# Two attentions and an MLP in one core: three blocks become one, with each stage's start placed in the stage ahead of it

## The chip, the cores and the metric

One Trainium2 chip, one of its cores. A core has five engines that run their own instruction streams and meet only at semaphores: TensorE (PE, with its weight loads as PEld), VectorE (DVE), ScalarE (ACT), GpSimd (POOL) and SyncE (SP), which here issues nearly all DMAs. The metric is the device time of one launch in microseconds (us).

## The reference, cut to what matters

Everything is float32, batch B = 8, 256 latent rows, 512 features.

```python
# stage 1, attention 0: queries from x (256 rows), keys and values from ctx and x (512 rows), 16 heads of 32
h = concatenate([ctx, x], axis=1)
attn = softmax(where(mask, (x @ q_w + q_b) @ k.T / 32, -inf))     # per head
y_mid = (attn @ v) @ out_w + out_b + x
# stage 2, MLP: 512 -> 2048 -> 512 on 2048 tokens
y_mlp = gelu(rmsnorm(y_mid, postnorm_w) @ w1 + b1) @ w2 + b2 + x
# stage 3, attention 1: 256 channels, 512 positions, 16 heads of 16, keys and values from ctx
q, k, v = Wq @ y_mlp, Wk @ ctx, Wv @ ctx
y = Wo @ (softmax(q.T @ k / 4) @ v) + bo + y_mlp
```

## The kernel before, in words

Every product of full precision is made of three: each operand is split into a rounded part `hi` (one ACT or POOL instruction) and the rest `lo` (one DVE or POOL subtraction), and `split_product` (lines 34 to 36) issues hi·hi, hi·lo and lo·hi into one PSUM bank.

`program` calls three functions, and each opens its own `nc.Block()`, its own SBUF tiles (an `ExitStack` that frees them on leaving) and its own semaphores. So a stage starts when all engines have ended the one ahead of it, and only then issues its first load.

In each function one written-out list of steps gives the order for all engines. Every engine walks the same list and does its own part of each step, in order.

- **attention0** works in 32 units (8 batches of 4 groups of 4 heads). The steps of unit u are `ST` (transposed scores, line 333, exponentials on ACT, line 405), `AV` (values, line 353, of the unit before), `ADD` (sums over keys, line 245, half the heads on DVE and half on POOL), `AV` with x = 2 (row sums by a product with ones, line 357), `N` (reciprocal and scaling, lines 463 to 468), `S` (scores for the row maxima, lines 306 and 449), `M` (the maxima turned and sent by DMA into the key tile, lines 317, 455, 564), and, three units ahead, `Q`, `K`, `STACK` (12 DMAs that restack the heads, line 234). `OUT` (line 474) makes the result of a batch.
- **mlp** works in 4 pairs of batches, 512 tokens each. `L` loads them, `N` makes the norm (squares, sums, a square root on ACT, line 775, scaling), `T` transposes (lines 726, 779, 836). Then for f = 0 to 15: `M1 f` is 12 products, a gelu (line 784), a copy (788) and the `lo` subtraction on DVE (842); `M2 f` is 12 products into four accumulator banks. `M1` runs two ahead: M2 f, M1 f+2. The weights come in 8 chunks `W`: two loads of 512 KB, two roundings on ACT (769, 771), two subtractions on POOL (869, 872), two stage buffers.
- **attention1** works in 32 units as well (8 batches of 4 groups). Ahead of its first `ST` (line 1216) stand: weights loaded and split, x loaded and split on POOL (1331, 1333), `Q`, `K`, `V`, `SPLIT` (1342 to 1346) and `STACK` (1146), all 8 pairs of `S` for unit 0 and 5 pairs for unit 1 (line 1196, each pair read by one DVE maximum, line 1298), and `M` (1207, 1266, 1429). Two pairs of banks alternate for `S`.

Of the kernel before, what the change touches and what calls it, by code (L numbers as in the profile page):

```python
# [13 lines left out]
P = 128  # L27
BANK = 512
MASKED = -1.0e30

# [8 lines left out]
def wait_apart(eng, started, *waits):  # L39


    values = [value if isinstance(value, int) else eng.to_reg(value) for _, value in waits]
    eng.wait_ge(started, 1)
    for (sem, _), value in zip(waits, values):
        eng.wait_ge(sem, value)


def attention0(nc, psum, latents, hT, mask, w_q, w_k, w_v, w_out, b_qkv, b_out, y_mid):

# [12 lines left out]
    TURN = 2 * FT  # L66
    TURNS = B // 2
# [8 lines left out]
    with ExitStack() as ctx:  # L76
        def sb(name, shape, dt=F32):
            return ctx.enter_context(nc.sbuf_tensor("a0_" + name, shape, dt))

        def sem(name):  # L80
            return ctx.enter_context(nc.semaphore("a0_" + name))

        W_hi = sb("W_hi", [P, 4, FT, F], F32R)
        W_lo = sb("W_lo", [P, 4, FT, F], F32R)


        QKS = sb("QKS", [P, RING, HPG, QK], F32R)
        PT = sb("PT", [P, PT_HEADS, KT * LAT])
        V = sb("V", [P, 2, KT, F])
        hT_hi = sb("hT_hi", [P, FT, KEYS], F32R)  # L90
        hT_lo = sb("hT_lo", [P, FT, KEYS], F32R)
        stage = sb("stage", [P, 2, KEYS])
        OT_hi = sb("OT_hi", [P, FT, LAT], F32R)
        OT_lo = sb("OT_lo", [P, FT, LAT], F32R)
        srcA = sb("srcA", [P, QK], F32R)
        srcB = sb("srcB", [P, QK], F32R)
        srcC = sb("srcC", [P, QK], F32R)
        xb = sb("xb", [P, QT, F])
        bo = sb("bo", [P, F])
        ident = sb("ident", [P, P])  # L100
        ones = sb("ones", [P, D])
        bias = sb("bias", [P, 3, FT])
        rsum = sb("rsum", [P, LAT])
        oscaled = sb("oscaled", [P, LAT])
        mx = sb("mx", [P, QT, HPG])
        mrow = sb("mrow", [HPG, LAT], F32R)
        mask_d = nc.dram_tensor("mask_rows", (B, 1, HPG, KEYS), F32, kind="Internal").ap()


        mask_i = xb[0:B, 0, 0:KEYS - LAT].bitcast(I32)  # L110
        mask_r = bo[0:B, :]
        stagew = PT[:, :, :].rearrange("p (m s) n -> p m (s n)", m=4)

        w_loaded = [sem(f"w_loaded{m}") for m in range(4)]
        small_loaded = sem("small_loaded")
        bo_loaded = sem("bo_loaded")
        w_hi = sem("w_hi")
        w_lo = sem("w_lo")
        masked = sem("masked")
        mask_stored = sem("mask_stored")  # L120
        ident_zero = sem("ident_zero")
        ident_ready = sem("ident_ready")
        ones_ready = sem("ones_ready")
        fixed_rows = sem("fixed_rows")
        gen_filled = sem("gen_filled")
        gen_released = sem("gen_released")
        ht_loaded = [sem("ht_loaded0"), sem("ht_loaded1")]
        ht_hi = sem("ht_hi")
        ht_lo = sem("ht_lo")
        qk_hi = sem("qk_hi")  # L130
        qk_copied = sem("qk_copied")
        stack_loaded = [sem(f"stack_loaded{r}") for r in range(RING)]
        max_loaded = sem("max_loaded")

        st_filled = sem("st_filled")
        exp_done = sem("exp_done")
        av_done = sem("av_done")
        outs_done = sem("outs_done")
        half_added = sem("half_added")
        half_added_pool = sem("half_added_pool")  # L140
        added = sem("added")
        added_pool = sem("added_pool")
        recip_done = sem("recip_done")
        o_scaled = sem("o_scaled")
        o_hi = sem("o_hi")
        o_lo = sem("o_lo")
        x_loaded = [sem(f"x_loaded{t}") for t in range(QT)]
        bo_added = sem("bo_added")
        y_stored = [sem(f"y_stored{t}") for t in range(QT)]
        mask_loaded = [sem(f"mask_loaded{r}") for r in range(RING)]  # L150
        STACK = 16 * 3 * HPG

        PROLOGUE = [("HL", 0, 0), ("HL", 0, 1), ("HT", 0, 0), ("HL", 0, 2), ("HT", 0, 1), ("HL", 0, 3),
                    ("HT", 0, 2), ("HT", 0, 3), ("Q", 0, 0), ("K", 0, 0), ("STACK", 0, 0),
                    ("HL", 1, 0), ("HL", 1, 1), ("Q", 1, 0), ("K", 1, 0), ("V", 0, 0), ("V", 0, 1)]
        PROLOGUE += [("S", 0, j) for j in range(HPG)] + [("M", 0, 0), ("STACK", 1, 0)]
        PROLOGUE += [("Q", 2, 0), ("K", 2, 0), ("V", 0, 2), ("V", 0, 3), ("S", 1, 0), ("STACK", 2, 0)]

        def step(lu, first, last):

            g, b = lu % FT, lu // FT
            units = TURN if last else 2 * TURN
            project = lu + AHEAD < units
            more = not (last and b == 1)
            out = []
            for j in range(HPG):
                out += [("ST", lu, j)]
                if not (first and lu == 0):
                    out += [("AV", lu - 1, x) for x in ((0,), (1,), (), (2,))[j]]
                if j < 2 and g == 1 and not (first and b == 0):  # L170
                    out += [("OUT", b - 1, j)]
                if j == 3 and lu + 1 < units:
                    out += [("M", lu + 1, 0)]
                if j == 3 and g == 0 and more:
                    out += [("HT", b + 1, 0), ("HT", b + 1, 1), ("HL", b + 1, 2), ("HL", b + 1, 3)]
                u, part = lu + 1 + (j + 1) // HPG, (j + 1) % HPG
                if u < units:
                    out += [("S", u, part)]
                out += [("ADD", lu - 1, 0)] * (j == 1 and not (first and lu == 0))
                out += [("Q", lu + AHEAD, 0)] * (j == 1 and project)  # L180
                out += [("K", lu + AHEAD, 0)] * (j == 2 and project)
            out += [("N", lu - 1, 0)] * (not (first and lu == 0))
            out += [("STACK", lu + AHEAD, 0)] * project
            if g == 0:
                out += [("HT", b + 1, 2), ("HT", b + 1, 3)] * more
            out += [("V", b + 1, n) for n in ((), (0,), (1, 2), (3,))[g]] * more
            if g == 1:
                out += [("HL", b + 2, 0), ("HL", b + 2, 1)] * (not last)
            if g == 2:
                out += [("XL", b, 0), ("XL", b, 1)]  # L190
            if g == 3:
                out += [("XB", b, 0), ("XB", b, 1)]
            return out

        USES = {"S": QT, "Q": 1, "K": 1, "M": 1, "V": 1, "OUT": 1}
# [732 lines left out]

# [568 lines left out]
```

## Time and profile before

| | |
|---|---|
| time, median of 3 runs | 1556.58 us (1555.94 to 1557.32) |
| the profiled execution, its own time | 1556.16 us |
| its span, first to last instruction | 1554.3 us |
| TensorE busy (matmul), share of the span | 1351.0 us, 87% |
| VectorE, ScalarE, GpSimd busy | 59%, 42%, 38% |
| mean granted TensorE clock | 0.932 of full |
| moved by DMA | 134.58 MB, mean 87 GB/s |

The span lies inside the run's own time, 1.9 us shorter. Busy shares are averages over three stages that have different limits, so what matters for an edit at a border is read at that border. A granted clock of 0.5 is the level of 1.2 GHz, 1.0 that of 2.4 GHz.

### The profile page before, as it was taken

Reading aid. Unit: us, or ns where it says so; the run is one execution under the profiler, and the core shown is the slowest. Engines: PE = TensorE matmul, PEld = TensorE weight load, DVE = VectorE, ACT = ScalarE, POOL = GpSimd, SP = SyncE. Lnnn points to the kernel's source line nnn. Section 1 sums busy time; section 2 is a strip of 40 time slices with the busy share of each in tenths; the row PEclk is TensorE's granted clock in tenths of the full one; section 3 lists DMA queues with packets and bytes.
Section 4 is the critical chain, followed back from the end, with each engine's and each line's share of the span. In section 5 each row is a group of like instructions: output and inputs, shape, how many; then the busy total and the mean of one; then the engine's idle time right before and its main releaser. Section 6 shows DMA issues by size and latency. Waiting matters only on the chain. (4 is left out here: it accounts for less than half of the span.)

```text
span 1554.3 us, 20676 instructions
## 1 busy us (share of the span) xinstructions
PE 1351.0 (87%) x7712; PEld 889.0 (57%) x7712; DVE 913.1 (59%) x1144; ACT 649.5 (42%) x1174; POOL 583.4 (38%) x576
## 2 busy tenths in 40 slices
PE   5898989989898974399999999956999998999983
PEld 3676766667676752287888888842444443444331
DVE  5487878787787866313232321146777766777750
ACT  3233334333333322244333322213776766677771
POOL 3143434333443424254100101043467646657533
PEclk9899999999999977599999999976999999999996
DMA  5433433343333320430202001027464565554421
GB/s 188 106 91 89 113 97 89 103 112 94 99 96 90 90 62 14 155 135 28 82 1 82 0 4 51 0 86 130 68 130 112 95 128 111 88 136 84 105 64 56
DMA packets 71475, 134.58 MB, mean 87 GB/s; under 512 B 17944, under 2 KB 23456, under 8 KB 71376
## 3 DMA queue, kind: packets, MB, share of 16 engines
q1 hardware_dynamic: 62864, 123.15, 32.4%
q0 software_dynamic: 8224, 9.52, 2.2%
q8 instruction: 62, 1.02, 0.3%
q10 hardware_dynamic: 288, 0.59, 0.1%
q14 instruction: 37, 0.30, 0.1%
HBM read 56.65 MB, written 13.21 MB: 45 GB/s over the span
## 5 line engine op out<-in xcount | busy, mean ns | idle before, releaser
L1298 DVE TENSOR_REDUCE a_mx<-ps 128x2 f32<-128x1024 f32 x256 | 308.7, 1222 | 108.8 <-PE ps L1196 108.8
L1260 ACT ACTIVATE a_PT<-ps 128x512 f32<-128x512 f32 x512 | 272.5, 595 | 106.5 <-PE ps L1216 106.2
L245 POOL TENSOR_TENSOR a_PT<-a_PT 128x256 f32<-128x256 f32 (+1 forms) x128 | 148.8, 1191 | 294.0 <-PE ps L353 294.0
L1216 PE MATMUL ps<-a_QKS 49*128 49x512 f32 x512 | 197.7, 462 | 21.1 <-DMA a_QKS<-a_mrow 12.4
L1196 PE MATMUL ps<-a_QKS 48*128 48x512 f32 x512 | 197.9, 480 | 16.4 <-DMA a_QKS<-a_srcM 12.1
L842 DVE TENSOR_TENSOR m_g_lo<-m_g,m_g_hi 128x512 fp32r<-128x512 f32 x64 | 46.8, 731 | 265.5 <-ACT m_g_hi L788 265.0
L1216 PEld LDWEIGHTS ps<-a_QKS 49*128 49x128 f32 x512 | 82.7, 189 | 181.2 <-ACT a_PT L1260 120.5
L449 DVE TENSOR_REDUCE a_mx<-ps 128x1 f32<-128x512 f32 x256 | 163.3, 679 | 31.6 <-PE ps L306 31.2
L405 ACT ACTIVATE a_PT<-ps 128x512 f32<-128x512 f32 x256 | 137.7, 593 | 75.9 <-PE ps L333 74.2
L1226 PE MATMUL ps<-a_PT,a_V 128*32 128x512 f32 x1024 | 138.9, 615 | 0.2 <-ACT a_PT L1260 0.2
L784 ACT ACTIVATE m_g<-ps,m_b_col 128x512 f32<-128x512 f32 x64 | 44.1, 689 | 222.8 <-PE ps L36 222.7
L245 DVE TENSOR_TENSOR a_PT<-a_PT 128x256 f32<-128x256 f32 (+1 forms) x128 | 117.6, 977 | 6.5 <-PE ps L353 6.5
L394 ACT ACTIVATE a_srcA<-ps,a_bias 128x256 fp32r<-128x256 f32 x64 | 37.0, 582 | 176.4 <-PE ps L36 89.9
L333 PE MATMUL ps<-a_QKS 98*128 98x256 f32 x512 | 86.4, 292 | 21.0 <-DMA a_QKS<-a_mrow 18.4
L34 PE MATMUL ps<-m_nT_hi,m_W_hi 128*128 128x512 f32 x256 | 101.0, 395 | 2.5 <-DVE m_nT_lo L836 1.6
L34 PE MATMUL ps<-a_hT_hi,a_W_hi 128*128 128x256 f32 (+1 forms) x256 | 87.9, 343 | 17.4 <-DVE a_hT_lo L434 17.2
L34 PE MATMUL ps<-m_W_hi,m_g_hi 128*128 128x512 f32 x256 | 100.5, 392 | 2.4 <-DVE m_g_lo L842 2.4
L35 PE MATMUL ps<-m_nT_lo,m_W_hi 128*128 128x512 f32 x256 | 100.4, 392 | 0.0
L36 PE MATMUL ps<-m_nT_hi,m_W_lo 128*128 128x512 f32 x256 | 100.4, 392 | 0.0
L36 PE MATMUL ps<-m_W_hi,m_g_lo 128*128 128x512 f32 x256 | 99.7, 389 | 0.0
L35 PE MATMUL ps<-m_W_lo,m_g_hi 128*128 128x512 f32 x256 | 99.6, 389 | 0.0
L333 PEld LDWEIGHTS ps<-a_QKS 98*128 98x128 f32 x512 | 78.6, 196 | 35.1 <-DMA a_QKS<-a_mrow 23.4
(139 smaller groups left out, 2614.0 us busy)
## 6 DMA issues: line engine op xcount, KB each, us to landing
a_QKS<-a_srcM SPq DMA_DIRECT2D x128, 128.0 KB, 5.1
a_QKS<-a_srcA SPq DMA_DIRECT2D x126, 96.0 KB, 2.1
a_QKS<-a_srcB SPq DMA_DIRECT2D x126, 96.0 KB, 2.2
a_QKS<-a_srcC SPq DMA_DIRECT2D x126, 96.0 KB, 2.2
a_stage<-hT SPq DMA_DIRECT2D x32, 256.0 KB, 3.0
m_stage<-w SPq DMA_DIRECT2D x16, 512.0 KB, 4.6
a_QKS<-a_srcA SPq DMA_DIRECT2D x64, 128.0 KB, 4.4
a_recips<-recips_rows POOLq DMA_DIRECT2D x32, 256.0 KB, 3.8
```

What stands on the lines that cost most here:

```text
L34: pe.matmul(out, w_hi, m_hi, start=first, stop=False)
L35: pe.matmul(out, w_hi, m_lo, start=False, stop=False)
L36: return pe.matmul(out, w_lo, m_hi, start=False, stop=last)
L245: eng.tensor_tensor(PT[:, head, 0:n], PT[:, head, 0:n], PT[:, head, n:2 * n], ALU.add).then_inc(step_sem, 1)
L333: mm = pe.matmul(psum[:, p % ST_BANKS, k * LAT:(k + 1) * LAT], QKS[0:98, slot, x, LAT + kt * P:LAT + (kt + 1) * P], QKS[0:98, slot, x, 0:L ...
L405: act.activation(PT[:, h % PT_HEADS, half * BANK:(half + 1) * BANK], psum[:, p % ST_BANKS, :], ACT.Exp, scale=SCALE).then_inc(exp_done, 1)
L449: dve.tensor_reduce(mx[:, q, x:x + 1], psum[:, GEN[(n + q) % len(GEN)], :], AX_X, ALU.max).then_inc(gen_released, 1)
L1196: mm = pe.matmul(psum[:, bank + x % 2, :], QKS[rows, slot, pair, q * P:(q + 1) * P], QKS[rows, slot, pair, L:2 * L], start=True, stop=True)
L1216: pe.matmul(psum[:, bank, :], QKS[rows, slot, pair, L + kt * P:L + (kt + 1) * P], QKS[rows, slot, pair, 0:L], start=True, stop=True).then_ ...
L1226: mm = pe.matmul(psum[j * ROWS:(j + 1) * ROWS, OBANK, :], V[:, b % 2, 2 * x + g // 2, g % 2, j, :], PT[:, x, j, :], start=(x == 0), stop=( ...
L1260: act.activation(PT[:, kt, 2 * a + pair, :], psum[:, c.piece % ST_BANKS, :], ACT.Exp, scale=SCALE).then_inc(ring_done, 1)
L1298: dve.tensor_reduce(mx[:, v % 2, q, pair:pair + 3:2], psum[:, bank:bank + 2, :], AX_X, ALU.max).then_inc(gen_released, 1)
```

## The change

All three stages become one block. Each stage function no longer runs anything: it returns five functions (one for each engine) and its steps in parts. `plan` writes one order of all steps, and every engine walks it.

```diff
+def plan(first, first_parts, middle, last, last_parts):
+    out = [(first, part) for part in first_parts[:30]]
...
+    m(("C", 0, 0), ("L", 0, 0), ("WL", 0, 0))
+    out.append((first, first_parts[30]))
+    m(("W", 0, 0), ("WL", 0, 1), ("N", 0, 0))
+    out.append((first, first_parts[31]))
+    m(("W", 0, 1), ("WL", 0, 2), ("N", 0, 1), ("ROOT", 0, 0))
+    out.append((first, first_parts[32]))
+    av0, av1, add, av2, norm, out0, out1 = [[s] for s in first_parts[33]]
+    out.append((first, av0 + av1 + add))
+    m(*[("T", 0, x) for x in range(4)], ("W", 0, 2), ("M1", 0, 0))
+    out.append((first, av2 + norm))
+    m(("M1", 0, 1), ("M1", 0, 2), ("M1", 0, 3))
+    m(("WL", 0, 3))
+    out.append((first, out0 + out1))
+    EARLY = 4
+    HOOKS = {(1, 0): ["load x"], (2, 0): ["split x"], (4, 0): ["load w"], (6, 0): ["split w", "fixed 0"],
+             (7, 0): ["project"], (8, 0): ["fixed 1"], (12, 0): ["ones"]}
+    e = 0
+    for f in (10, 11, 12, 13):
+        for where in range(3):
+            HOOKS.setdefault((f, where), []).append(f"early {e}")
+            e += 1
+    HOOKS[14, 0] = ["early 12"]
+    HOOKS[14, 2] = ["project 1", "values 0", "max"]
+    HOOKS[15, 0] = ["values 1", "zeros"]
+    HOOKS[15, 2] = ["next x"]
+    for p in range(4):
+        for f in range(16):
+            z(*HOOKS.get((f, 0), []) * (p == 3))
...
+            z(*HOOKS.get((f, 1), []) * (p == 3))
+            m(("M2", p, f))
+            z(*HOOKS.get((f, 2), []) * (p == 3))
+            if f + 2 < 16 and not (p == 0 and f + 2 < EARLY):
+                m(("M1", p, f + 2))
...
+    # attention1, TensorE and VectorE, the thirteen early pairs of S (two banks, 0 and 1)
+            if kind == "SE":
+                e = EARLY.index((v, x))
...
+                if e == 0:
+                    pe.wait_ge(ring_done, 2)
                 else:
+                    pe.wait_ge(early_read, e)
...
+                dve.wait_ge(early_filled, e + 1)
+                dve.tensor_reduce(mx[:, v % 2, x // PAIRS, x % PAIRS:x % PAIRS + 3:2],
+                                  psum[:, EARLY_BANK:EARLY_BANK + 2, :], AX_X, ALU.max).then_inc(early_read, 1)
```

`first_parts[30]` to `[32]` are the steps of units 29 to 31 of attention 0, `[33]` its end. In the last MLP pair (p = 3) the hooks place steps of attention 1: "project" is Q, K, SPLIT and both STACKs of units 0 and 1; "project 1" Q, K and SPLIT of the next two; "values" are `VE`, the products V of batch 0, copied out by ACT instead of DVE; "max" is M of unit 0 and a STACK.

The other parts of the diff serve this. Tiles lie at addresses written out by hand, so that a tile of the next stage takes the place of one already read, behind a wait on that stage's semaphore: weight chunk 1 of the MLP waits for the scores of unit 29, chunk 3 for unit 31, and the last quarter of attention 1's exponentials waits for the MLP's last stores (`before.y_stored`), as they write over the tile that these read. The MLP's banks are renumbered (M1 in 2 and 3, transposes in 0 and 1, accumulators in 5, 4, 6, 7). `N` is cut in two: the sums, and `ROOT` from the square root on. Loads of weight chunks (`WL`) are steps apart from their splits (`W`). One identity tile serves all stages, and the helper `wait_apart`, with its additional wait on a semaphore `started`, goes.

## Rows read from the trace of the kernel before

**Rows 1.** The page, part 1: busy us and share of the span.

```profile
PE 1351.0 (87%) x7712; PEld 889.0 (57%) x7712; DVE 913.1 (59%) x1144; ACT 649.5 (42%) x1174; POOL 583.4 (38%) x576
```

**Rows 2.** Windows: stretch, length, busy us by engine, PEclk, DMA share, GB/s.

```profile
593.70:628.60 34.90, 19.57 (x120) 11.50 (x120) 16.14 (x18) 5.72 (x11) 12.78 (x10) 0.70 0.07 23
628.60:657.60 29.00, 3.91 (x16) 3.00 (x16) 14.07 (x19) 7.04 (x9) 5.14 (x4) 0.55 0.49 164
657.60:1018.70 361.10, 357.71 (x1584) 294.37 (x1584) 88.16 (x134) 113.88 (x164) 56.84 (x30) 0.99 0.13 44
1018.70:1071.60 52.90, 22.20 (x78) 13.49 (x79) 26.59 (x26) 5.36 (x9) 26.35 (x21) 0.62 0.49 116
```

**Rows 3.** Timeline, attention 0's end and MLP's start: start, us, engine, line, idle before.

```profile
594.58 1.08 ACT L405 ACTIVATE a_PT<-ps 128x512 f32<-128x512 f32 x2
...
598.87 4.64 DVE L245 TENSOR_TENSOR a_PT<-a_PT 128x512 f32<-128x512 f32 x4 [3.74 <-PE ps L353]
...
616.71 1.08 PE L357 MATMUL ps<-a_PT,a_ones 128*32 128x256 f32 x8 [5.42 <-POOL a_PT L245]
...
628.17 0.39 PE L36 MATMUL ps<-a_W_hi,a_OT_lo 128*128 128x512 f32 x1
...
631.86 0.33 SPq L886 DMA_DIRECT2D m_b_col<-b  x1
...
640.32 1.22 DVE L807 TENSOR_TENSOR m_square<-m_xt 128x1024 f32<-128x1024 f32 x1 [11.03 <-DMA m_xt<-y_mid]
...
653.30 1.61 DVE L836 SCALAR_TENSOR_TENSOR m_nT_lo<-ps,m_norm_col,m_nT_hi 128x512 fp32r<-128x512 f32 x2 [1.95 <-ACT m_nT_hi L779]
...
657.64 0.79 PE L34 MATMUL ps<-m_nT_hi,m_W_hi 128*128 128x512 f32 x1 [1.57 <-DVE m_nT_lo L836]
...
665.36 0.39 PE L34 MATMUL ps<-m_W_hi,m_g_hi 128*128 128x512 f32 x1
```

**Rows 4.** Timeline, MLP's end and attention 1's start.

```profile
1018.27 0.39 PE L36 MATMUL ps<-m_W_hi,m_g_lo 128*128 128x512 f32 x1
...
1047.26 0.65 SPq L1146 DMA_DIRECT2D a_QKS<-a_srcA  x1
...
1055.65 1.22 PE L1196 MATMUL ps<-a_QKS 48*128 48x512 f32 x4 [9.25 <-DMA a_QKS<-a_srcM]
...
1067.40 1.31 SPq L1429 DMA_DIRECT2D a_QKS<-a_mrow  x2
...
1071.61 0.62 PE L1216 MATMUL ps<-a_QKS 49*128 49x512 f32 x1
```

**Rows 5.** Timeline inside the last MLP pair: gelu, copy, subtraction, next gelu.

```profile
1002.37 0.69 ACT L784 ACTIVATE m_g<-ps,m_b_col 128x512 f32<-128x512 f32 x1 [4.09 <-PE ps L36]
...
1003.10 0.63 ACT L788 ACTIVATE m_g_hi<-m_g 128x512 fp32r<-128x512 f32 x1
...
1003.76 0.69 DVE L842 TENSOR_TENSOR m_g_lo<-m_g,m_g_hi 128x512 fp32r<-128x512 f32 x1 [4.75 <-ACT m_g_hi L788]
...
1007.81 0.69 ACT L784 ACTIVATE m_g<-ps,m_b_col 128x512 f32<-128x512 f32 x1 [4.09 <-PE ps L36]
```

**Rows 6.** Groups of instructions: count, busy us, mean ns; the last is a DMA row.

```profile
L1298 DVE TENSOR_REDUCE a_mx<-ps 128x2 f32<-128x1024 f32 x256 | 308.7, 1222 | 108.8 <-PE ps L1196 108.8
...
L769 ACT ACTIVATE m_W_hi<-m_stage 128x1024 fp32r<-128x1024 f32 x8 | 8.4, 1048 | 22.6 <-DMA m_stage<-w 22.6
...
L775 ACT ACT_TABLE_LOAD x4 | 5.1, 1283 | 0.1
...
L869 POOL TENSOR_TENSOR m_W_lo<-m_stage,m_W_hi 128x1024 fp32r<-128x1024 f32 x8 | 19.8, 2476 | 51.7 <-ACT m_W_hi L769 51.7
...
a_stage<-ctx SPq DMA_DIRECT2D x8, 512.0 KB, 6.0
```

**Rows 7.** Windows behind one wait of PE and around another, columns as in Rows 2.

```profile
485.00:491.60 6.60, 4.42 (x23) 2.75 (x24) 5.00 (x7) 2.52 (x5) 0.00 (x0) 0.50 0.71 199
708.50:711.00 2.50, 0.65 (x4) 0.23 (x3) 2.19 (x5) 2.42 (x5) 0.00 (x0) 1.00 1.00 363
```

**Rows 8.** Waits of PE between 478 and 492: total, times, longest us.

```profile
PE ps L333 <- DMA a_QKS<-a_mrow: 1.9, 1, 1.9
```

More of the change, by code:

```diff
@@ new lines, in step @@
+    def step(u):
+        g, b = u % FT, u // FT
+        project = u + AHEAD < UNITS
+        more = b + 1 < B
+        out = []
+        for j in range(HPG):
+            out += [("ST", u, j)]
+            if u > 0:
+                out += [("AV", u - 1, x) for x in ((0,), (1,), (), (2,))[j]]
+            if j < 2 and g == 1 and b > 0:
+                out += [("OUT", b - 1, j)]
+            if j == 3 and u + 1 < UNITS:
+                out += [("M", u + 1, 0)]
+            if j == 3 and g == 0 and more:
+                out += [("HT", b + 1, 0), ("HT", b + 1, 1), ("HL", b + 1, 2), ("HL", b + 1, 3)]
+            v, part = u + 1 + (j + 1) // HPG, (j + 1) % HPG
+            if v < UNITS:
+                out += [("S", v, part)]
+            out += [("ADD", u - 1, 0)] * (j == 1 and u > 0)
+            out += [("Q", u + AHEAD, 0)] * (j == 1 and project)
+            out += [("K", u + AHEAD, 0)] * (j == 2 and project)
+        out += [("N", u - 1, 0)] * (u > 0)
+        out += [("STACK", u + AHEAD, 0)] * project
+        if g == 0:
+            out += [("HT", b + 1, 2), ("HT", b + 1, 3)] * more
+        out += [("V", b + 1, n) for n in ((), (0,), (1, 2), (3,))[g]] * more
+        if g == 1:
+            out += [("HL", b + 2, 0), ("HL", b + 2, 1)] * (b + 2 < B)
+        if g == 2:
+            out += [("XL", b, 0), ("XL", b, 1)]
+        if g == 3:
+            out += [("XB", b, 0), ("XB", b, 1)]
+        return out
@@ new lines, in attention0 @@
+    USES = {"S": QT, "Q": 1, "K": 1, "M": 1, "V": 1, "OUT": 1}
+    END = [("AV", UNITS - 1, 0), ("AV", UNITS - 1, 1), ("ADD", UNITS - 1, 0), ("AV", UNITS - 1, 2),
+           ("N", UNITS - 1, 0), ("OUT", B - 1, 0), ("OUT", B - 1, 1)]
+    use_of, parts, n = {}, [], 0
+    for items in [START] + [step(u) for u in range(UNITS)] + [END]:
+        part = []
+        for item in items:
+            part.append((*item, n))
+            use_of[item] = n
+            n += USES.get(item[0], 0)
+        parts.append(part)
@@ new lines, in attention0, with load_stack, add_up @@
+    ALL_USES = n
+    def load_stack(eng, u, heads):
+        for j in heads:
+            rows = slice(j * D, (j + 1) * D)
+            for r, src in enumerate((srcA, srcB, srcC)):
+                eng.dma_start(QKS[r * D:(r + 1) * D, u % RING, j, :].bitcast(F32),
+                              src[rows, :].bitcast(F32)).then_inc(stack_loaded[u % RING], 16)
+    def add_up(eng, u, heads, half, done):
+        for step_sem, before, width in ((half, None, 2 * LAT), (done, half, LAT)):
+            for k, j in enumerate(heads):
+                head = (HPG * u + j) % PT_HEADS
+                if before is not None:
+                    eng.wait_ge(before, 2 * u + k + 1)
+                eng.tensor_tensor(PT[:, head, 0:width], PT[:, head, 0:width], PT[:, head, width:2 * width],
+                                  ALU.add).then_inc(step_sem, 1)
@@ new lines, in attention0 @@
+    done = A0Done(projected=(gen_filled, use_of["K", UNITS - 1, 0] + 1),
+                  stacked=(stack_loaded[(UNITS - 1) % RING], UNITS // RING * STACK),
+                  slots=[(st_filled, PIECES * (UNITS - RING + s + 1)) for s in range(RING)],
+                  pt_free=[(av_done, UNITS - 1), (av_done, UNITS)],
+                  v_even=(outs_done, UNITS - FT),
+                  out_read=(gen_filled, use_of["OUT", B - 1, 1] + 1),
+                  y_stored=y_stored, exps=(exp_done, PIECES * UNITS), recips=(o_lo, UNITS),
+                  gens=(gen_released, ALL_USES))
@@ L607, in mlp @@
+    return Stage(tensor, scalar, vector, gpsimd, sync), parts, done
+MlpDone = namedtuple("MlpDone", "turned w_split m2_done m2_before acc_read acc_filled gelu_done y_stored m1_filled")
+def mlp(nc, ctx, psum, ident, before, y_mid, latents, w1, w2, b1, b2, norm_w, y_out):
     B, LAT, F = latents.shape
@@ new lines, in attention1 @@
+    STACK = 16 * 3 * 2
+    EARLY = [(0, i) for i in range(NST // 2)] + [(1, i) for i in range(AHEAD // 2)]
+    HEAD = {"load x": [("XL", 0, 0)],
+            "split x": [("X", 0, 0), ("X", 0, 1)],
+            "load w": [("WL", 0, 0)],
+            "split w": [("W", m, 0) for m in range(4)],
+            "fixed 0": [("FIX", 0, 0), ("FIX", 1, 0)],
+            "project": [("Q", 0, 0), ("K", 0, 0), ("SPLIT", 0, 0), ("STACK", 0, 0), ("STACK", 0, 1)],
+            "fixed 1": [("FIX", 2, 0), ("FIX", 3, 0)],
+            "ones": [("ONES", 0, 0)]}
@@ new lines, in attention1 @@
+    END = [("AV", UNITS - 1, KT - 1), ("OC", UNITS // 2 - 2, 0), ("R", UNITS // 2 - 1, 0), ("RL", B - 1, 0),
+           ("SC", UNITS // 2 - 1, 0), ("OH", UNITS // 2 - 1, 0), ("OC", UNITS // 2 - 1, 0),
+           ("OUT", B - 1, 0), ("OUT", B - 1, 1)]
+    parts, last_s, ends = {}, {}, {}
+    use, piece = 0, 0
+    for name, items in [*HEAD.items(), *((u, step(u)) for u in range(UNITS)), ("end", END)]:
+        part = []
+        for kind, v, x in items:
+            end = None
+            if kind == "AV":
+                end = ends[v, HPG * (x + 1) - 1]
+            if kind == "STACK":
+                end = ends.get((2 * v + x - RING, NST - 1))
+            if kind == "M":
+                end = last_s.get((v, NST - 1))
+            part.append((kind, v, x, Marks(use, piece), end))
+            use += kind in ("V", "OUT") or (kind == "S" and x % 2 == 1)
+            piece += kind in ("ST", "M", "Q", "K", "VE")
+            if kind == "ST":
+                ends[v, x] = piece
+            if kind == "S":
+                last_s[v, x] = use
+        parts[name] = part
```

2261 lines of the change are left out of this document (1056 added, 1205 removed), and 3 rows, old and new, of the table START.

## The prediction

> **What bounds the kernel now.** I read the page first, then windows cut at the borders of the stages, then the timeline at both borders, and last groups of instructions for durations.
>
> PE is busy for 1351 of 1554.3 us [rows 1], so it bounds the kernel wherever the stages run. The windows [rows 2] show where it does not. In the MLP (657.6 to 1018.7) PE is busy 357.7 of 361.1 us. Three stretches are thin: the tail of attention 0 (34.9 us, PE 19.6), the border to the MLP (29.0 us, PE 3.9) and the border to attention 1 (52.9 us, PE 22.2, most of it at the clock of 1.2 GHz). Everything the change can win lies in these 116.8 us; inside the stages it leaves PE's products as they are.
>
> At the first border attention 0's last product ends at 628.56 and the MLP's first starts at 657.64 [rows 3]. Between them the block changes (first DMA of the new one at 631.86), the tokens load, the norm is made (square at 640.32), and four transposes follow. At the second border the last MLP product ends at 1018.66 and the first ST of attention 1 starts at 1071.61 [rows 4]. In between a chain runs of loads, splits, Q and K, restacking (first issue 1047.26, first S 1055.65, so 8.4 us), thirteen S pairs and the maxima.
>
> **First border, part by part.** The MLP's start moves into units 29 to 31 and the end. On PE it needs no new instruction. The others carry more, ahead of the attention's own work in their order.
>
> *Unit 30.* ACT rounds chunk 0 (two instructions, 2.1 us [rows 6]), DVE squares and sums (1.22 for the square [rows 3], the sum taken as equal, 2.4 us), POOL subtracts twice (5.0 us [rows 6]). PE can run three ST banks ahead of ACT, and POOL and DVE stand idle in this unit too, so most of it is covered. I take 1 us on the path (bounds 0 and the 2.4 of DVE).
>
> *Unit 31* is dearer. Its exponentials start at 594.58, right after ACT's part of N, and ADD at 598.87 after a wait of DVE for 3.74 us [rows 3]. Now ACT first rounds chunk 1 (2.1) and then stands at the square root until DVE has its sums. DVE was free at 598.87 - 3.74 = 595.1 (596.1 with the 1 us above), takes 2.4 us and, with POOL subtracting at the same time, say 1 to 1.5 more, so near 600. After the tiny root comes the table load for the exponentials, 1.3 us [rows 6]: they start near 601.6, 7 us late. AV of unit 30 stands behind the first of them in PE's order (three banks), so it ends near 604.4, and DVE's rest of the norm (five tiny instructions and four scalings of 512 columns, estimated at 3 us) ends there too. ADD starts at 604.5 for 598.87: 5.6 us late in all. Bounds: 2.3 (DVE alone, 3.74 us of cover used up against 2.4 + 3.0 and some hand-over) and 9 (all of ACT's 7 us plus contention).
>
> The Trainium skill ("ScalarE: Activation LUTs", What ACT_TABLE_LOAD costs) says that each switch of table set costs 2.66 us, a load of 1.28 us plus a drain of about 1.38 us. The load agrees with the row [rows 6]; with the drain twice in unit 31 the sum would lose up to 2.8 us more.
>
> *The end.* POOL, not DVE, released the row sums at 616.71 [rows 3], so DVE's last ADD ended before; I take 616.1. T 0 and T 1 fit under it; what then remains of T is the chain that took from 653.30 to 657.64, 4.3 us [rows 3]. M1 0 runs at the low clock as before: 5.0 us, since M1 0 and 1 took the 7.7 from 657.64 to 665.36 [rows 3] and a warm one takes 2.7 (half of the 5.44 between two gelus [rows 5]). Then row sums (0.8), M1 1 to 3 (8.2), under which DVE and ACT do N, OUT twice (5.4), and DVE's read of it (0.8). The sum from 616.1 is 24.5: M2 0 starts at 640.6, and with the 5.6 at 646.2. Before, it started at 665.36 [rows 3] with only M1 0 and 1 done; two M1 are worth 5.4, so the like moment was 670.8. **The first border gives 24.6 us** (bounds 20 and 28, from the bounds of unit 31).
>
> **Second border.** The old stretch is 52.95 us [rows 4]. What the new order puts in line on PE instead:
> - Q and K of units 0 and 1, and of the next two: 24 products of 512 columns, 5.4 us at 0.227 (5.44 us for 24, from the gelus at 1002.37 and 1007.81 [rows 5]).
> - V: 24 products of 256 columns, estimated at half, 2.9 us. Transposes of M: 0.5 us.
> - Thirteen S pairs, 0.3 to 0.45 us each: 5 us.
> - The waits inside these pairs. There is one pair of banks, so a pair waits until DVE has read the last one. At f = 10 to 13, "early" pairs stand at (f,0) and (f,1) directly behind M1 f+1. DVE must first do that M1's subtraction, which ends 2.1 us after the gelu starts (1002.37 to 1004.45 [rows 5]), then the maximum, 1.22 us [rows 6]. So the second pair starts some 3.3 us after the first could have, with PE idle for about 3.2 us. The pair at (f,2) has M2 before it and M1 behind it and hides. Four times 3.2 is 12.8, and 0.4 at f = 14: 13.2 us.
> - First ST: max leaves PE behind V and is followed by V and M2 15 (4.2 us). The old way from the DMA issue at 1067.40 to ST was at most 4.2 us [rows 4], so 0.5 us remains.
>
> That is 27.5 us, so 25.5 us are won before three effects. First, clock. The granted clock was 0.50, the level of 1.2 GHz, from 485.0 to 491.6, with a wait of PE for 1.9 us in that stretch of attention 0, and it stayed at 1.00 over a wait of some 2 us in the MLP, PE busy 0.65 of 2.5 us [rows 7, 8]. So about 2 us goes either way; mine are 3.2 us and come every 9 us. If a drop of 6.6 us follows each, dense products lose 3.3 us, four times 13; if none, 0. I take 10 us, since the drop is the likelier. Second, before, ST began at the low clock; now it will be warm: 2 us back. Third, the DMA queue. STACK of unit 2 (8.4 us to the first S, as above), two loads of x (6.0 us landing [rows 6]) and the MLP's last stores go out in this order on SP, and the last quarter of unit 0's exponentials waits for those stores. 8.4 and 6.0 from about the end of M2 15 are 14 us, while exponential 12 of 16 is due at about 11 (a unit takes 15 us, 1554.3 - 1071.6 over 32): 2 us on PE (bounds 0 and 5). **The second border gives 15.5 us** (bounds 8 and 28).
>
> The rest is costed at nothing. Loads and splits of x and weights in pair 3 lie on SP, POOL and ACT, where M1's gelu and copy take 1.4 us of every 5.44 [rows 5]; if one g_lo were late for it, PE would wait as it did behind 708.5, some 2 us once [rows 7]. The restacking started at f = 7 (ready by 8 + 8.4 us after it, f = 10 comes after 19). Gone `started` waits have no row; PE never issued one, so 0, at most 1 us won.
>
> **Sum.** 24.6 + 15.5 = 40.1. The profiled execution's own time is 1556.16 us (its span 1554.3 and 1.9 around it), 0.4 below the median; 1556.16 - 40.1 = 1516.1, against the median 1516.5. I predict 1516.
>
> **Rivals.**
> - *The clock stays up in pair 3*: [rows 7] has one wait of some 2 us without a drop. 10 us more are won: 1506.
> - *The tail of attention 0 pays more*: the norm and the root hold ACT and DVE for 9 us and not 5.6, and the stores are late by 5 and not 2: 1522.
> - *Switching functions costs ACT more than its load*: a switch of table that took as long again as its load of 1.28 us [rows 6] would hold the exponentials of unit 31 for 2.6 us more, at the root and back: 1519. The row has only 0.1 us of idle ahead of four loads, which speaks against it. This is the drain of "ScalarE: Activation LUTs" in the Trainium skill, quoted above.
> - *The first border's work is not early at all*: chunk 0 or the tokens come late behind SP's new waits (SP first waits for the last STACK to land), and only the change of block, 628.56 to 631.86 [rows 3], 3.3 us, goes. Then 1556.2 - 3.3 - 15.5 = 1537. Against it: the tokens are needed only in unit 30, a whole unit after their load is placed.
> - *Slower*: the clock falls in pair 3 and stays down. PE's 87 us of pair 3 (16 times 5.44) at 1.2 GHz take 87 more, so 1516 + 87 - 10 = 1593. It decides against the change from about 50 us of products at the low level. The MLP's 361 us ran at 0.99 [rows 2], which speaks against it.
>
> **Chances.** Forecast 1511 to 1521: 0.45. Clock stays up (around 1506): 0.22. Tail and stores pay more (around 1522): 0.15. Switching costs more: 0.05. Not early: 0.07. Clock stays down: 0.03. A measurement of this kernel can tell 0.2% (3.1 us) from no change; within it 0.01, and mishaps below or above the cases 0.02. The range 1500 to 1531 leaves out the two last rivals. Faster 0.95, same 0.01, slower 0.04.
>
> **What would show it.** M2 0 should start near 641 to 650 in the new trace with M1 3 behind it. First exponential of unit 31 5 to 8 us after ACT's N. In pair 3 four waits of PE near 3.2 us, released by the DVE maximum, and clock drops after them. ST of unit 0 within 2 us of the last M2. If the maxima do not wait behind g_lo, or PE's windows there stay at 1.00, the time is near 1506; if W chunks are late, PE idles ahead of M1 0.

## Result, and the profile of the changed kernel

The changed kernel takes 1516.99 us (median of 4 runs, 1512.15 to 1518.9) beside 1556.95 us for the kernel before, measured with it: ratio 0.974, 95% interval 0.971 to 0.976. The forecast was 1516. The profiled execution took 1517.32 us, its span is 1515.5. The total fits better than its parts: one step that I had costed at 2 us cost 10.3 us and a stretch at the low clock, and other terms made up for it.

The page, busy time by engine (answers to [rows 1]), and windows of the stretches (columns of [rows 2]):

```profile
PE 1350.8 (89%) x7712; PEld 888.1 (59%) x7712; DVE 903.4 (60%) x1136; ACT 651.7 (43%) x1179; POOL 587.0 (39%) x576
```

```profile
596.00:622.70 26.70, 12.85 (x82) 7.48 (x82) 19.26 (x25) 9.60 (x16) 15.41 (x12) 0.56 0.15 52
622.70:643.40 20.70, 19.84 (x81) 15.17 (x81) 6.74 (x9) 9.94 (x14) 8.56 (x4) 0.87 0.03 13
643.40:964.70 321.30, 319.06 (x1427) 263.67 (x1428) 82.82 (x125) 99.08 (x145) 58.72 (x37) 1.00 0.19 58
964.70:1011.90 47.20, 35.70 (x124) 23.70 (x122) 17.11 (x16) 5.55 (x9) 3.52 (x1) 0.86 0.04 5
1011.90:1026.00 14.10, 12.99 (x72) 10.29 (x70) 5.72 (x7) 5.90 (x12) 5.95 (x6) 1.00 0.08 16
1026.00:1060.00 34.00, 23.48 (x135) 10.54 (x136) 16.45 (x16) 16.74 (x33) 11.82 (x9) 0.80 0.53 135
```

PE's busy time is the same to 0.2 us; idle time was removed, and nothing else. The border to the MLP is dense from 622.7 on. What is thin now: the tail of attention 0 up to 622.7, the stretch of the early pairs (964.7 to 1011.9), and the first units of attention 1.

Timeline of the first border (answers to [rows 3]):

```profile
592.88 1.22 DVE L653 TENSOR_TENSOR m_square<-m_xt 128x1024 f32<-128x1024 f32 x1
...
594.36 1.28 ACT L624 ACT_TABLE_LOAD   x1
596.27 2.33 POOL L706 TENSOR_TENSOR m_W_lo<-m_stage,m_W_hi 128x1024 fp32r<-128x1024 f32 x1
596.38 0.20 ACT L624 ACTIVATE m_root<-m_mean 128x4 f32<-128x4 f32 x1 [0.73 <-DVE m_mean L658]
596.60 1.28 ACT L331 ACT_TABLE_LOAD   x1
596.83 1.80 DVE L663 TENSOR_TENSOR m_corr<-m_mean,m_r 128x4 f32<-128x4 f32 x1
597.89 2.08 ACT L331 ACTIVATE a_PT<-ps 128x512 f32<-128x512 f32 x4
...
601.27 4.65 DVE L196 TENSOR_TENSOR a_PT<-a_PT 128x512 f32<-128x512 f32 x4 [0.33 <-PE ps L281]
...
619.19 1.97 PE L577 MATMUL ps<-ident,m_xt 128*128 128x128 f32 x8 [4.11 <-DVE m_nT_lo L681]
622.73 0.79 PE L25 MATMUL ps<-m_nT_hi,m_W_hi 128*128 128x512 f32 x1 [1.56 <-DVE m_nT_lo L681]
...
643.39 0.47 PE L25 MATMUL ps<-m_W_hi,m_g_hi 128*128 128x512 f32 x1 [0.83 <-issue]
```

M1 0 starts at 622.73 for 657.64, M2 0 at 643.39 with four M1 done, for 665.36 with two.

Timeline of the second border (answers to [rows 4] and, for the two lines of ACT and DVE, to [rows 5]): two early pairs, then the first ST, then the place that I missed.

```profile
965.04 0.49 PE L1015 MATMUL ps<-a_QKS 48*128 48x512 f32 x2
965.15 0.69 ACT L637 ACTIVATE m_g<-ps,m_b_col 128x512 f32<-128x512 f32 x1 [4.08 <-PE ps L27]
966.53 0.69 DVE L689 TENSOR_TENSOR m_g_lo<-m_g,m_g_hi 128x512 fp32r<-128x512 f32 x1 [4.74 <-ACT m_g_hi L642]
967.14 1.22 DVE L1127 TENSOR_REDUCE a_mx<-ps 128x2 f32<-128x1024 f32 x1
968.41 0.50 PE L1015 MATMUL ps<-a_QKS 48*128 48x512 f32 x2 [2.88 <-DVE a_mx L1127]
...
1023.22 0.61 SPq L957 DMA_DIRECT2D a_QKS<-a_srcA  x1
1023.94 0.50 PE L1045 MATMUL ps<-a_QKS 49*128 49x512 f32 x1
...
1027.48 0.52 SPq L1234 DMA_DIRECT2D a_stage<-y_mlp  x1
1028.03 0.69 SPq L1234 DMA_DIRECT2D a_stage<-ctx  x1
...
1034.33 1.04 POOL L1161 CAST a_X_hi<-a_stage 128x1024 fp32r<-128x1024 f32 x1 [9.41 <-DMA a_stage<-ctx]
1035.44 2.34 POOL L1163 TENSOR_TENSOR a_X_lo<-a_stage,a_X_hi 128x1024 fp32r<-128x1024 f32 x1
...
1037.84 0.79 PE L25 MATMUL ps<-a_X_hi,a_W_hi 128*128 128x512 f32 x1 [10.27 <-POOL a_X_lo L1163]
```

The first ST now follows the last M2 with no wait. But some 4 us later PE reaches Q of batch 1, which the new order of unit 0 has at i = 5, and stands for 10.27 us: POOL splits batch 1's x only at 1034.33, since its loads left SP at 1027.48, behind the restacking of unit 2.

Windows of PE's clock (columns of [rows 2]) in the low stretches of the second border, the dense one between, and the stretch of the long wait:

```profile
969.40:972.60 3.20, 3.20 (x9) 2.42 (x8) 0.78 (x1) 0.00 (x0) 0.00 (x0) 0.50 0.00 0
972.80:979.40 6.60, 4.49 (x19) 2.73 (x17) 2.34 (x3) 1.32 (x2) 0.00 (x0) 1.00 0.00 0
979.60:986.20 6.60, 6.04 (x14) 4.08 (x14) 1.73 (x2) 0.00 (x0) 0.00 (x0) 0.50 0.00 0
993.30:996.50 3.20, 3.20 (x9) 2.18 (x10) 1.23 (x1) 0.00 (x0) 0.00 (x0) 0.50 0.00 0
1000.00:1027.00 27.00, 22.97 (x113) 16.63 (x111) 10.39 (x12) 8.51 (x16) 5.95 (x6) 1.00 0.08 17
1027.50:1040.90 13.40, 3.13 (x10) 2.03 (x10) 1.47 (x2) 1.03 (x3) 6.42 (x4) 0.50 1.00 239
```

**How traces are compared.** In attention 0 the same code reaches the reciprocal of unit 28 at 573.3 to 577.8 us in the thirteen traces, mostly by where the clock falls (573.32 in the changed kernel's profile, 576.18 before). So each trace is read from there. The table gives the distance to M2 0, from M2 0 to the first ST, and from there to the span's end.

| kernel | to M2 0 | M2 0 to ST | ST to end |
|---|---|---|---|
| before (M2 0 with two M1 done) | 89.2 | 406.3 | 482.7 |
| changed | 70.1 | 380.6 | 491.6 |
| e1, x of batch 1 early | 70.4 | 377.5 | 478.8 |
| e2, pairs apart | 70.0 | 373.2 | 492.1 |
| e3, root late | 67.4 | 379.3 | 486.3 |
| e6, all three | 67.7 | 374.9 | 477.3 |
| e7, pairs spread | 67.7 | 366.6 | 481.6 |
| e11, ADD late | 68.7 | 366.6 | 476.9 |
| e4, first border undone | 99.7 | 381.5 | 492.4 |
| e5, second undone, one pair of banks | 70.0 | 416.3 | 487.2 |
| e8, both undone, one pair of banks | 99.7 | 414.3 | 490.2 |
| e9, second undone as before | 70.1 | 394.5 | 478.5 |
| e10, both undone as before | 97.8 | 394.1 | 481.1 |

The first column repeats within 0.4 us where the code up to there is the same, but for e10, which runs e4's code up to M2 0 and is 2.0 us shorter. The second moves by up to 4 us between kernels that differ in it only by when x is loaded (377.5 in e1, 381.5 in e4), and the last by up to 6 (486.3 in e3, 492.4 in e4), with the places where the clock falls. e4's trace as a whole took 1551.93 us, 10 more than the median of its runs.

The runs were made in three sessions after the first, each with the kernel before beside them: it took 1555.96 us there for e1, e2, e3 and e6, 1559.12 for e4, e5, e7 and e8, and 1559.31 for e9, e10 and e11. So a difference between runs of two sessions is uncertain by about 3 us more than the times alone show. Where this matters the ratios to the kernel before of the same session are given as well.

### The profile page after: what moved, and what is told of

Same layout as the page of the kernel before. It is cut to its first block, busy times and chain, and to the rows that moved or that the text cites. A ratio compares the mean times of both kernels' runs of the same rounds, so it can differ in the third digit from the quotient of the medians.

```text
span 1515.5 us, 20278 instructions
## 1 busy us (share of the span) xinstructions
PE 1350.8 (89%) x7712; PEld 888.1 (59%) x7712; DVE 903.4 (60%) x1136; ACT 651.7 (43%) x1179; POOL 587.0 (39%) x576
## 4 chain that ended last, share of the span: by engine, by line
PE 55%; DVE 21%; DMA 8%; POOL 6%; issue 4%; ACT 3%; SPq 3%; ACTq 0%; POOLq 0%; DVEq 0%
PE ps L25 12%; PE ps L26 11%; PE ps L27 11%; DVE a_PT L196 6%; DVE a_mx L370 5%; PE ps L1045 5%; PE ps L281 5%; PE ps L1056 4%; PE ps L242 2%; DVE a_rsum L385 2%; PE ps L261 2%; DMA a_flat<-sums_rows 2%; DMA a_QKS<-a_mrow 1%; SPq L186 1%; POOL a_O L1212 1%
## 5 line engine op out<-in xcount | busy, mean ns | idle before, releaser
L1138 DVE TENSOR_REDUCE a_mx<-ps 128x2 f32<-128x1024 f32 x243 | 293.6, 1221 | 103.1 <-PE ps L1026 103.0
L1026 PE MATMUL ps<-a_QKS 48*128 48x512 f32 x486 | 188.0, 464 | 4.2 <-DMA a_QKS<-a_srcM 3.6
L25 PE MATMUL ps<-a_hT_hi,a_W_hi 128*128 128x256 f32 (+1 forms) x256 | 88.0, 344 | 17.3 <-DVE a_hT_lo L356 17.1
```

The source lines that it names most:

```text
L25: pe.matmul(out, w_hi, m_hi, start=first, stop=False)
L1026: mm = pe.matmul(psum[:, bank + x % 2, :], QKS[rows, slot, pair, q * P:(q + 1) * P], QKS[rows, slot, pair, L:2 * L], start=True, stop=True)
L1138: dve.tensor_reduce(mx[:, v % 2, q, pair:pair + 3:2], psum[:, bank:bank + 2, :], AX_X, ALU.max).then_inc(gen_released, 1)
```

## Experiments

**e1: where the 10.3 us come from.**

```diff
-    HEAD["values 1"] = [("VE", 0, 1), ("XL", 1, 0)]
+    HEAD["load x 1"] = [("XL", 1, 0)]
+    HEAD["values 1"] = [("VE", 0, 1)]
-             (7, 0): ["project"], (8, 0): ["fixed 1"], (12, 0): ["ones"]}
+             (7, 0): ["project"], (8, 0): ["fixed 1", "load x 1"], (12, 0): ["ones"]}
```

> Only the loads of batch 1's x move, from behind the restacking of unit 2 to f = 8 of pair 3. Theory (the loads stand on SP behind the restacking's wait for the splits, so POOL's splits and Q of batch 1 come late): they issue some 65 us earlier, the 10.3 us that PE waited ahead of Q of batch 1 in unit 0 goes, and with it the 13.7 us at the 1.2 GHz level that followed; 8 to 12 us come off, 1505 to 1509. Rival 1 (the last stores of the MLP, or the exponentials' wait for them, are what is late): a wait of some 8 us stays in unit 0 and under 2 us come off, 1515 to 1517. Rival 2 (POOL is late with its splits whatever the loads do, since they stand behind the split of Q and K): a wait of 3 to 6 us stays, 1509 to 1513.

1504.65 us (1502.91 to 1506.37), 12.3 below the changed kernel (11 by the ratios, 0.9665 and 0.9736) and just below the theory's band. Its timeline has the loads at 965.35 and PE at Q of batch 1 with a wait that ACT ends:

```profile
965.35 0.51 SPq L1235 DMA_DIRECT2D a_stage<-y_mlp  x1
...
1025.49 1.05 POOL L1162 CAST a_X_hi<-a_stage 128x1024 fp32r<-128x1024 f32 x1
...
1029.04 0.79 PE L25 MATMUL ps<-a_X_hi,a_W_hi 128*128 128x512 f32 x1 [0.94 <-ACT a_PT L1104]
```

The MLP's last stores go out at 1027.79 (1028.77 in the changed kernel), and no exponential waits for them. Both rivals fall; the loads' place on SP is the cause. Of the 13.7 us at the low level behind the long wait 6.8 are left (1028.0 to 1034.8), so not all of it hung on that wait. The last column says the same, and doesn't rest on a single trace: it is 486.3 to 492.4 in the four kernels in which only these loads are late (changed, e2, e3, e4) and 476.9 to 481.6 in the four that load x at f = 8 (e1, e6, e7, e11), 12 us apart on average.

**e2: the waits inside the pairs.** `for where in range(3)` becomes `for where in (0, 2, 2)`.

> Only the middle one of the three early S pairs of f = 10 to 13 moves, from ahead of M2 to behind it. Theory (PE waits 2.88 us at each because the pair before it is read only after the last M1's subtraction): two pairs behind M2 then wait only for one maximum, about 1 us; four times 1.9 us go, 1509, and if the waits were what let the clock fall for 13.6 us in pair 3, up to 6.8 us more, 1503. Rival 1 (the wait is the exchange of the pair of banks itself, wherever the pairs stand): four waits of about 2.9 us move behind M2, 1516 to 1518. Rival 2 (the clock falls for another reason than these waits): the waits go and the low stretches stay, 1509 to 1511.

1508.96 us (1503.75 to 1516.92), 8.0 below the changed kernel (6 by the ratios). The second column falls by 7.4 (380.6 to 373.2). Each of the four waits is 1.32 to 1.41 us instead of 2.88, 6.1 us in all; I had said about 1. The clock still falls behind three of them, and no longer than 3.4 us at a time:

```profile
970.45 0.50 PE L1015 MATMUL ps<-a_QKS 48*128 48x512 f32 x2 [1.32 <-DVE a_mx L1127]
```

```profile
979.80:983.00 3.20, 3.20 (x9) 2.53 (x8) 0.97 (x1) 0.00 (x0) 1.03 (x1) 0.50 0.00 0
990.10:993.30 3.20, 3.20 (x9) 2.55 (x8) 0.92 (x1) 0.00 (x0) 0.00 (x0) 0.50 0.00 0
1000.30:1003.50 3.20, 3.20 (x9) 2.49 (x8) 0.89 (x1) 0.00 (x0) 0.00 (x0) 0.50 0.00 0
```

So the theory of the waits holds, and that of the clock is left open here: shorter waits did not spare it.

**e3: the root out of the way of unit 31.** The line `("ROOT", 0, 0)` moves from ahead of `first_parts[32]` to behind it.

> Only the square root and the scaling of tokens of pair 0 move, from ahead of unit 31 to behind it; the sums of squares stay. Theory (unit 31 starts 5.3 us late because ACT stands at the root and then loads a table, and DVE does the root's small operations ahead of ADD): ADD of unit 30 starts about 4.5 us earlier, DVE's part (4.6 us) falls partly into its gap of 2.8 us behind unit 30's norm and costs 1.8 us there; 2.5 to 4 us come off, 1513 to 1514.5. Rival (the tail is bound by the chain AV, ADD, row sums, norm, and the delay was hidden further on): under 1 us, 1516 to 1517; or the transposes of the MLP now wait for the scaling and the gain is given back, 1517 to 1519.

1515.51 us (1510.44 to 1518.45), 1.5 below the changed kernel and not to be told from it by the times (ratio to the kernel before 0.9738, against 0.9736). It lies between the theory's band and the rival's, so the times decide for neither. The trace shows where the gain went. ADD of unit 30 starts 7.63 us behind unit 29's reciprocal instead of 11.56, so 3.9 earlier. Then DVE has the scaling, beside POOL's ADD:

```profile
611.55 0.18 DVE L661 RECIPROCAL m_r<-m_root 128x4 f32<-128x4 f32 x1 [1.03 <-ACT m_root L624]
...
612.56 3.68 DVE L672 TENSOR_SCALAR m_xt<-m_xt,m_rstd 128x512 f32<-128x512 f32 x4
616.39 2.12 DVE L196 TENSOR_TENSOR a_PT<-a_PT 128x512 f32<-128x512 f32 x2
```

The four scalings take 3.68 us where they took 1.68, the last ADD and the transposes stand behind them, and M1 0 starts 1.6 us earlier than in the changed kernel, counted from unit 28; M2 0 gains 2.7.

**e6: the three together.**

> The three moves together: x of batch 1 loaded at f = 8, the middle early pair behind M2, the root behind unit 31. If they are independent (theory) the gains add: 10, 8 to 13, and 3 us, so 1491 to 1497. If two of them draw on the same thing (the clock, which falls in any case somewhere near the border), less than their sum: 1498 to 1505.

1497.64 us (1496.49 to 1501.52). The single gains of 12.3, 8.0 and 1.5 would give 1495; they add up to within 3 us. The time lies between the two bands, just above the theory's; by the ratios the gains are 11.1, 6.1 and -0.3, together 16.9, and e6 has 17.4, so they are independent within the noise.

**e7: no two pairs side by side.** As e6, and:

```diff
-    for f in (10, 11, 12, 13):
-        for where in (0, 2, 2):
-            HOOKS.setdefault((f, where), []).append(f"early {e}")
-            e += 1
-    HOOKS[14, 0] = ["early 12"]
-    HOOKS[14, 2] = ["project 1", "values 0", "max"]
+    for f, where in [(8, 2)] + [(f, w) for f in range(9, 14) for w in (0, 2)] + [(14, 0), (14, 2)]:
+        HOOKS.setdefault((f, where), []).append(f"early {e}")
+        e += 1
+    HOOKS[14, 2] += ["project 1", "values 0", "max"]
```

("split w" goes to (5, 2) and "project" to (6, 1).)

> As e6, with the early S pairs of attention 1 spread so that no two stand together: one at each place ahead of M2 and behind it, from behind M2 of f = 8 on (weights split and Q, K of unit 0 half a step to a step earlier for it). Theory (the waits of 1.32 us that e6 still has at four places are what lets the clock fall for 3.4 us after three of them): the four waits go (5.3 us) and the low stretches of pair 3 with them (10.2 us, 5.1 us lost): 1487 to 1491, about 10 less than e6. Rival 1 (the clock falls there whatever PE waits for): 1492 to 1494. Rival 2 (a pair ahead of M2 now waits for the maximum behind the last subtraction, at every place): 1496 to 1502.

1491.95 us (1490.45 to 1496.68), 5.7 below e6, and 9.7 by the ratios (0.9562 against 0.9624), as they are of two sessions; ratio to the kernel before 0.956 (0.954 to 0.959), the best of all. The time lies at the edge between the theory's band and rival 1's, so the trace has to decide. The second column falls by 8.3. PE has no wait over 0.4 us ahead of a pair; one of 1.41 us is left behind the last, ahead of Q at 999.16. The window over all of them stands at the level of 2.4 GHz throughout:

```profile
950.00:1008.00 58.00, 56.51 (x252) 41.40 (x250) 22.58 (x24) 12.22 (x21) 10.51 (x8) 1.00 0.26 44
```

That settles what e2 left open: in this stretch the clock fell behind waits of 2.88 and of 1.32 us alike, and not once they were gone but for a single one. The other traces agree. e11 below, with the same spread, has no low stretch here either. e1, e3 and e4 keep the four waits of 2.88 us and have 6.8, 6.8 and 17.1 us at the low level, behind two, two and all four of them; the changed kernel has 13.6 behind three. So how often the clock falls behind such waits differs from one execution to the next, and the price of one trace is one draw: 3.4 to 8.5 us lost.

**e11: the last ADD behind the transposes.** As e7, with `add` issued after the four T and ahead of M1 0.

> As e7, with the last ADD of attention 0 behind the four transposes of the MLP's pair 0 in every engine's order. Theory (in the changed kernel T 2 and 3 wait 4.1 us because their subtraction stands on DVE behind the 4.6 us of ADD, while the row sums that need ADD are due only behind M1 0): the four transposes take 4.3 us from the end of the scaling, M1 0 starts 2.5 us earlier; 1488.5 to 1490.5. Rival (the row sums are then late behind M1 0 and PE waits there instead): 1491 to 1494.

1496.95 us, but from 1488.25 to 1503.8. The median lies above both bands, but the profiled execution is the fastest of the six (1488.25). The trace favours the rival: M1 0 starts 0.8 us earlier than in e7, the row sums then wait, and M2 0 is 1.0 later.

```profile
627.56 0.64 PE L284 MATMUL ps<-a_PT,a_ones 128*32 128x256 f32 x8 [1.32 <-DVE a_PT L196]
```

Why its times scatter by 15 us stays open; e7 is the version to keep.

**e4, e5, e8: undoing one border, and both.** In e4 all steps of the MLP's start come after `out1`; in e5 all parts of HEAD after the last M2; e8 does both. The block is one in all three.

> The first border alone is undone: every step of the MLP's start stands behind attention 0's last OUT, in the one block; the second border stays as changed. Theory (the traces show 24.5 us won there, of which 3.3 us are the change of block, which stays gone): 21 us slower than the changed kernel, 1536 to 1540. Rival (the early steps' cost in units 30 and 31 eats more of it than the traces seem to show, or the weights and tokens come early anyway since SP runs ahead): under 15 us slower, 1525 to 1532.

> The second border alone is undone: all that attention 1 starts with stands behind the last M2, in the one block and in the changed kernel's order (loads of batch 1's x behind the restacking of unit 2). Theory (20.3 us won there up to the first ST, of which about 3.5 us are the change of block): 17 us slower than the changed kernel, 1532 to 1537, and PE again waits 8 to 10 us ahead of Q of batch 1 in unit 0. Rival (that wait came from the early start of ST, not from the order on SP): it is gone here, and the time is 1523 to 1528.

> Both borders undone, one block left: what is measured is the change of block alone and the changed order inside the start of attention 1. Theory: the two changes of block give 3.3 us each (6.6 in all), the late loads of batch 1's x take 9 back: 1556 to 1560, the time before. Rival 1 (x is not late when everything is late): 1548 to 1551. Rival 2 (a change of block costs more than the 3.3 us from the last product to the first transfer, since SP and POOL also hold back what is behind them): below 1548.

e4: 1541.73 us (1540.36 to 1551.93), 24.7 above the changed kernel and 2 above the theory's band. The rival falls. M2 0 is 29.7 us later (27.7 in e10, whose code is the same up to there). Against the kernel before (89.2, and 5.4 for two more M1: 94.6) that is 5.1 late (3.2 in e10): with chunk 1 rounded ahead of the root, and POOL subtracting beside them, the root came 2.7 us after DVE was ready for it and DVE's tiny operations of the norm took up to 2.3 us each, so this undoing is worse than what was there.

e5: 1553.84 us (1550.13 to 1559.42), 37 above. e8: 1581.22 us (1580.87 to 1589.26), 22 above the kernel before. Both expectations missed, rivals too. A good part of the reason is in e5's timeline:

```profile
1025.86 0.80 PE L1015 MATMUL ps<-a_QKS 48*128 48x512 f32 x2 [13.61 <-DMA a_QKS<-a_srcM]
1027.97 0.80 PE L1015 MATMUL ps<-a_QKS 48*128 48x512 f32 x2 [1.32 <-DVE a_mx L1127]
1030.09 0.79 PE L1015 MATMUL ps<-a_QKS 48*128 48x512 f32 x2 [1.32 <-DVE a_mx L1127]
```

The early pairs have one pair of banks where S had two, so back to back they take 2.11 us each, 27.5 us for thirteen, at the low clock; S with two pairs of banks takes 1.13 us a pair there (the kernel before and e10, also at the low clock), so 12.7 us of it are the banks'. That cost belongs to the changed code only when the pairs stand together. Later PE waited 11.67 us for x of batch 1, as the theory said, so this wait does not hang on an early ST.

**e9, e10: the second border, and both, as the kernel before had them.** S with its two pairs of banks, V ahead of the maxima, `("XL", 1, 0)` ahead of S; e9 keeps the changed first border. The first border of e10 is e4's, with chunk 1 rounded ahead of the root, and so not quite that of the kernel before.

> The first run that put the start of attention 1 behind the last M2 kept the changed kernel's single pair of banks for the thirteen early S pairs, and there each pair took 2.11 us (PE waiting 1.32 us for each maximum). This one undoes the second border with the order and the banks of the kernel before: S uses the two rotating pairs of banks, the loads of batch 1's x stand ahead of S, V ahead of the maxima; the first border stays as changed. Theory (20.3 us were won up to the first ST, 3.5 of them by the block; the late x took 8.9 back): 8 us slower than the changed kernel, 1522 to 1529. Rival (the border is worth what the first run showed, 37 us, whatever the banks): 1548 to 1555.

> Both borders as in the kernel before, in one block. Theory (a change of block costs the 3.3 us from the last product to the first transfer, twice): 1547 to 1553. Rival 1 (the block change costs nothing, since the loads behind it were held by other waits): 1555 to 1558. Rival 2 (it costs more, with loads that now run ahead under the last products): below 1545.

e9: 1522.94 us (1520.66 to 1527.21), the theory's band; the rival falls. Of the 31 us between e5 and e9 the traces show 21.8 up to the first ST, 12.7 of them by the banks, while the rest can only be put down to the order, and 8.7 behind it, where x of batch 1 is no longer late. e10: 1547.24 us (1545.37 to 1551.57), ratio to before 0.994 (0.991 to 0.996), so 10.1 us with an interval of 6.4 to 14.0 that reaches the theory's 6.6. It lies in the theory's band. The trace of e10 is 5.5 us shorter than that of the kernel before (1548.8 to 1554.3). The 3.3 us for each change of block were too many: in e10 the first transfer of the next stage leaves 1.2 us behind the last product at both borders (629.66 and 1019.73), where it took 3.3 and 4.1 before (628.56 to 631.86, 1018.66 to 1022.76). That is 2.1 and 2.9, together 5.0.

```profile
630.84 0.38 SPq L722 DMA_DIRECT2D m_b_col<-b  x1
...
1020.95 0.45 SPq L1208 DMA_DIRECT2D a_stage<-y_mlp  x1
```

Of the kernel before, at the second border:

```profile
1022.76 0.37 SPq L1442 DMA_DIRECT2D a_PT<-wq  x1
```

These split the gain. One block instead of three: 10 us by the times, 5.5 by the traces. The MLP's start placed early: 1547.24 - 1522.94 = 24.3, of which some 3 us are e10's worse order at that border, by the traces (97.8 against 94.6). Attention 1's start placed early: 1522.94 - 1516.99 = 6.0, between two sessions (6.7 by the ratios), and uncertain by some 5 us either way. By the table 13.9 are won up to the first ST (394.5 to 380.6) and 13.1 lost behind it (478.5 to 491.6), 0.8 net; the other 5 of the 6.0 I can't place from two single traces.

## Why the prediction was right in its sum, and where it was not

- **First border, 24.6 us: right.** M2 0 came at 643.39; with the 2.9 us by which this trace was ahead in unit 28 that is 24.5 won against 670.8. ADD of unit 30 was 5.3 us late (forecast 5.6): 27.95 us behind unit 28's reciprocal instead of 22.69. The switch of tables cost its two loads of 1.28 us and no more; no idle time follows the second load (596.60 + 1.28, exponential at 597.89). The first load starts at 594.36, right behind the copy that ended at 594.34. The Trainium skill's drain of about 1.38 us ("ScalarE: Activation LUTs", What ACT_TABLE_LOAD costs) is not seen here.
- **The waits inside the pairs: right in place, 10% too large.** 2.88 us four times, 11.5 against 12.8, ended by the maximum that stands behind the subtraction.
- **Clock in pair 3: right in kind, half again too large.** 13.6 us at the low level, 6.8 lost, against 10; other traces with the same waits lose 3.4 to 8.5. e7 and e11, without the waits and without the low stretches, show the waits as its cause.
- **The wait ahead of the first ST: 0 for 0.5.** The second border up to ST gave 20.3 us, of which 1.6 lie in the MLP's body ahead of the pairs.
- **The step that failed is the third effect, "the DMA queue".** I listed what goes out on SP in order (restacking of unit 2, two loads of x, the MLP's stores), and then asked only who waits for the stores. I gave the exponentials 2 us. They did not wait. The loads of x in the same list did the harm: Q of batch 1 is placed at i = 5 of unit 0, a third of a unit in, and needs x loaded, landed (6 us) and split (3.4 us). From the first ST to the end the kernel lost 8.9 us against the one before (491.6 to 482.7), where I had 2 lost and 2 won. e1 shows that 12.3 us hung on this order (11 by the ratios). In the kernel before the loads of x stood ahead of S, and the whole run of S pairs covered them; the change took that cover away.
- **What made up for it:** 2.9 us of the clock's phase in attention 0 in the profiled execution (run-to-run scatter, not the change), 3.2 of clock and 1.3 of waits in pair 3, 1.6 in the MLP's body, 0.5 at ST. Together that is 9.5, but the stretch up to ST was only 4.8 above its forecast (20.3 to 15.5), so 1.8 went elsewhere in it. 2.9 and 4.8 are 7.7 against the 8.9 that were lost. So 1516 was hit partly by luck.
- **The warm clock at the first ST** came true for some 3 us only: from 1027.5 the clock was at the 1.2 GHz level for 13.7 us, with PE in the long wait.
- **Rivals.** "Not early" and "slower" did not happen: the level of 1.2 GHz lasted 3.4 to 6.8 us at a time in pair 3. "The clock stays up" is what e7 turned into a kernel. "The tail pays more" did not happen: ADD came 5.3 us late and not 9, and no exponential waited for the stores. "Switching functions costs more" did not either, as said above. "Not early" asked 3.3 us for the change of block, and e10 shows 2.1 at this border.

## What to carry to other kernels

When work is moved earlier, list for each queue everything that now stands behind the moved steps, and take from the consumer's program the time at which each item is first needed; the harm was done by the second item of a list of three whose last one I had checked. Work threaded into a dense stage belongs one piece at a time between pieces of that stage, never two that share a buffer side by side: here two together cost 1.3 to 2.9 us of wait, and more often than not a drop of the clock on top. And an undo measures the change only if it gives back the old buffers and the old order too; the plain undo of the second border showed 37 us, the faithful one 6.

## What the runs showed of the hardware

- Waits of PE for 1.32 us inside a stretch that is otherwise dense were followed by 3.4 us at the level of 1.2 GHz in three of four places (e2, e6), as with 2.88 us (3.4, 6.8 and 3.4 us in three of four; two of four in e1 and e3, four of four in e4). With a single wait of 1.41 us it did not fall there at all (e7).
- DVE's smallest operations are not small beside POOL. A `TENSOR_TENSOR` of 128x4 took 0.16 us alone and 1.8 us in unit 31, where it ended with POOL's subtraction of 128x1024 that ran at the same time (598.63 and 598.60); four scalings of 128x512 took 1.68 us in the one kernel and 3.68 in e3, beside POOL's ADD.
- The same steps reach unit 28 at moments that scatter by 4.5 us between profiled executions, mostly by how long attention 0 runs at the low level: 58 us of it in the changed kernel's trace and 68 in e5's, which is the latest. (Between the changed kernel's and that of the kernel before, 58 and 60 us, this explains only about half of the 2.9.) Differences of 3 us between two single traces need an anchor behind them.
